# A fused attention and expert kernel: the first stage and the first units in another order

## The chip, the cores and the metric

The kernel runs on one core of a Trainium2 chip. The metric is the device time of one execution in microseconds; the times given are medians of several. A core has TensorE (PE, and PEld for its weight loads), VectorE (DVE), ScalarE (ACT), GpSimd (POOL) and SyncE (SP), which issues most of the DMAs. Each engine works through its own list of instructions in order, and they meet only at semaphores.

## The reference

Eight sequences of 256 tokens by 256 features go through two blocks. The first is a gated (mLSTM-like) attention with 8 heads, in which keys and values are both the context; the second a soft mixture of 16 experts. In short:

```
q = layernorm(x);  k = v = ctx                       # per sequence: 256 x 256, 8 heads of 32
i, f = [q,k,v] @ Wi + bi, [q,k,v] @ Wf + bf
cs = cumsum(logsigmoid(f));  D = exp(cs_i - cs_j + i_j - rowmax), j <= i
C = (q_h k_h^T) * D / tau;  h = C v_h / (max(|sum C|, exp(-rowmax)) + 1e-6)
x = x + groupnorm_per_head(h) * gn_w + gn_b
xn = layernorm(layernorm(x)) * gamma + beta
logits = (xn / |xn|) @ (mu / |mu|_over_features) * scale
dispatch = softmax over tokens;  combine = softmax over slots
out = x + combine @ (gelu(dispatch^T xn @ w1 + b1) @ w2 + b2)
```

`|mu|`, the norm of each of the 256 slot columns, enters late, in `logits`; its squares are summed early in the kernel.

## The kernel before

Everything is hand-ordered: each engine has one block of code, and the calls in it are its order. A sequence is called a unit here (`b`, 0 to 7), and has two halves of 128 tokens (`c`); `v = 2b + c` counts the sixteen halves. Four units share one set of gate rows (group `g`, 0 or 1): 32 rows (unit by head) of 256 tokens.

*First stage.* SyncE loads x and the context. VectorE normalises (`stats`, `norm`), TensorE transposes q and k (`qk_transposes(t)`, L747 and L749), ScalarE copies them out (`qk_copy(t)`), and TensorE multiplies them with the gate weights (`gates(b)`, L761). Once four units are in, ScalarE copies the second half of the sums (`gate_sum`, L548) and VectorE builds the gate rows: `gate_rows_a` (L1167, L1171), after ScalarE's `softplus` `gate_rows_b` (a scan and G, L1184) and `gate_rows_c` (the running maximum M, its negative NM, CM at L1195). `split_rows(g)` splits NM and G into three bf16 parts each (MHL, GHL; L1201 to L1211), which SyncE then moves into single partitions (MROW, GROW).

*Arguments of the decays.* TensorE sums G and NM into PSUM (`args(v, half)`, L836 and L838, from MROW and GROW), and ScalarE takes the exponential (`decay`, L591). For the very first half `args_direct` (L850 to L856) does this in fp32 without MROW and GROW.

*Main loop* over v: `scores(v)` (L872), on VectorE `cmul(v)`, the product of scores and decay (L1286), then `pv` (L920). The first half's tokens reach the second one over a state: GpSimd scales the context (`ev`, L456), `state(b)` (L892), `factor(b)` (L899), and VectorE's `qf(b)` (L1276). `head_means(b)` (L1135, L1140, L1145) gives VM, which GpSimd's `centre(b)` (L362) subtracts from the context; `residual(b)` (L421) adds a vector to x. `recon`, `heads`, `post_a`, GpSimd's `head_rs` (a power, L462) and `post_b` form the group norm, two or three units later.

*Slot norms.* GpSimd squares mu (L444), TensorE sums (`mu_norms`, L777), VectorE floors (`floor_mu`, L1226), GpSimd takes the power, TensorE broadcasts (`mu_factors`, L784) and VectorE scales mu (`unit_mu`, L1233). `rows_transposes(g)` and `token_cols(g)` (L1219, L1220) bring the token factors TT into columns; the first of them shares PSUM bank 5 with the broadcast norms, and so waits for them before:

```
def token_cols(g):
    dve.wait_ge(rowsT_ps, g + 1)
    if g == 0:
        dve.wait_ge(mu_bc, 1)
```

After the loop come the logits, softmaxes and experts, which the change leaves alone.

## Time and profile before

| | |
|---|---|
| median of 3 runs | 186.16 us (185.81 to 187.54) |
| the profiled execution | 185.77 us, its span 184.0 us |
| busy: PE, DVE, ACT, POOL | 164.1, 139.5, 96.3, 91.3 us |
| stretch 119 to 150 us: PE, DVE, ACT busy | 29.41, 18.92, 21.71 of 31.00 us |
| stretch 69.3 to 77.5 us: PE, DVE busy | 8.08, 8.03 of 8.20 us |
| granted clock of TensorE | 0.50 in each microsecond from 46 to 52; 0.50 from 26 to 28; 1.00 in most others |
| POOL idle before its power of unit 3 (at 84.09 us) | 1.44 us |

The span reaches from the first to the last instruction of the profiled execution. Busy times of engines overlap; a stage is set by the engine that is full there, or by a wait from one to the next. The granted clock is 1.00 at 2.4 GHz and 0.50 at 1.2 GHz.

### The profile page before, as it was taken

To read this page: it belongs to the slowest core of one execution; us is meant where nothing else is said; L and a number is where in the kernel's file an instruction comes from. 1 tells how busy PE (TensorE), PEld (TensorE's weight loads), DVE (VectorE), ACT (ScalarE), POOL (GpSimd) and SP (SyncE) were. 2 spreads that over 40 slices of the span, in tenths; PEclk is the share of its full clock that TensorE was granted. 3 is DMA by queue.
4 is the path that set the end of the run, shared out by engine and by line. 5 is a ranking of instruction groups with operands and counts; after the bars stand their busy time and mean duration, and the time that the engine had idled before them with its cause. 6 is when DMAs were issued, how large, how long until landed. Compare 5 with 4: busy or idle time off the path is not lost.

```text
span 184.0 us, 4471 instructions
## 1 busy us (share of the span) xinstructions
PE 164.1 (89%) x1651; PEld 119.8 (65%) x1651; DVE 139.5 (76%) x348; ACT 96.3 (52%) x247; POOL 91.3 (50%) x129
## 2 busy tenths in 40 slices
PE   6889889986999999999999967899799978699993
PEld 2466546643676766767677855789699757476681
DVE  6689995899998899999999978958735711365643
ACT  8736642254446546667676468869758652500000
POOL 5455564774806979897595972743304340000000
PEclk9999978999579999999999999999999999999999
DMA  4899690000110000000001900000000000003324
GB/s 119 258 312 348 83 202 19 1 11 3 25 36 10 5 5 6 4 6 3 4 0 29 202 4 0 4 0 0 0 0 4 2 0 4 0 0 115 117 74 154
DMA packets 14101, 9.97 MB, mean 54 GB/s; under 512 B 5480, under 2 KB 14064, under 8 KB 14080
## 3 DMA queue, kind: packets, MB, share of 16 engines
q1 hardware_dynamic: 14048, 9.68, 19.8%
q8 instruction: 13, 0.21, 0.5%
q14 instruction: 8, 0.07, 0.1%
q10 hardware_dynamic: 32, 0.01, 0.0%
HBM read 7.39 MB, written 2.10 MB: 52 GB/s over the span
## 4 chain that ended last, share of the span: by engine, by line
PE 39%; DVE 37%; issue 9%; POOL 4%; ACT 4%; SPq 3%; DMA 2%; ACTq 0%; POOLq 0%; DVEq 0%
PE PS L1103 8%; PE PS L1009 6%; DVE W L1286 4%; PE PS L1091 4%; PE PS L963 4%; DVE D L1286 4%; DVE NRM L1316 3%; DVE QKT L1352 3%; DVE ST L1329 2%; PE PS L1074 2%; DMA X<-in_x 2%; DVE SS L1357 2%; DVE Q L1158 2%; DVE QKT L1345 2%; POOL SM L462 2%
## 5 line engine op out<-in xcount | busy, mean ns | idle before, releaser
L462 POOL TENSOR_TENSOR SM<-SM,neghalf 128x16 f32<-128x16 f32 x8 | 23.5, 2933 | 7.9 <-DVE SM L1308 7.9
L963 PE MATMUL PS<-MU,QKT 128*128 128x256 f32 x64 | 15.3, 381 | 0.7 <-ACT QKT L643 0.6
L591 ACT ACTIVATE D<-PS 128x512 f32<-128x512 f32 x16 | 9.4, 596 | 12.3 <-PE PS L838 10.2
L1103 PE MATMUL PS<-QKT,VE 128*128 128x256 f32 x64 | 14.6, 384 | 0.0
L513 POOL TENSOR_SCALAR QKT<-QKT,DR 128x256 f32<-128x256 f32 x16 | 7.5, 479 | 14.2 <-DVE DR L1366 14.1
L421 POOL TENSOR_TENSOR X<-X,GNB 128x512 f32<-128x512 f32 x8 | 11.2, 1398 | 6.3 <-PE PS L872 6.3
L1103 PEld LDWEIGHTS PS<-QKT,VE 128*128 128x128 f32 x64 | 11.9, 190 | 2.7 <-DVE QKT L1452 1.2
L872 PE MATMUL PS<-QKT 32*128 32x128 f32 x256 | 12.1, 306 | 1.7 <-DVE W L1286 1.7
L963 PEld LDWEIGHTS PS<-MU,QKT 128*128 128x128 f32 x64 | 11.8, 190 | 2.6 <-issue 1.1
L591 ACT ACTIVATE W<-PS 128x512 f32<-128x512 f32 x16 | 9.6, 598 | 7.4 <-PE PS L838 7.0
L872 PEld LDWEIGHTS PS<-QKT 32*128 32x128 f32 x256 | 9.0, 193 | 6.2 <-issue 2.3
L836 PE MATMUL PS<-late,identb 128*128 128x512 bf16 x30 | 11.7, 390 | 1.5 <-ACT W L591 0.7
L1462 DVE SCALAR_TENSOR_TENSOR QKT<-PS,RCI,Q 128x256 f32<-128x256 f32 x16 | 7.0, 479 | 7.9 <-PE PS L1103 7.9
L1361 DVE TENSOR_REDUCE DM<-PS 128x2 f32<-128x512 f32 x8 | 5.5, 688 | 9.1 <-PE PS L975 9.1
L541 ACT COPY QKT<-PS 128x512 f32<-128x512 f32 x16 | 8.5, 592 | 7.5 <-PE PS L749 7.5
L937 PE MATMUL PS<-RP,HOME 128*128 128x132 f32 x64 | 12.0, 312 | 0.1
L838 PE MATMUL PS<-MROW,GROW 128*128 128x512 bf16 x30 | 11.7, 391 | 0.0
L362 POOL TENSOR_TENSOR VE<-C,VM 128x248 f32<-128x248 f32 x16 | 10.2, 654 | 2.5 <-DVE VM L1145 2.5
L1009 PE MATMUL PS<-QKT 128*128 128x256 f32 x48 | 11.4, 379 | 0.0
L937 PEld LDWEIGHTS PS<-RP,HOME 128*128 128x128 f32 x64 | 8.8, 197 | 3.3 <-issue 3.3
L616 ACT COPY HB<-PS 128x272 f32<-128x272 f32 x16 | 6.1, 387 | 8.0 <-PE PS L940 6.8
L1286 DVE TENSOR_TENSOR D<-PS,D 128x1024 f32<-128x1024 f32 x8 | 9.7, 1218 | 0.5 <-PE PS L872 0.5
(181 smaller groups left out, 440.6 us busy)
## 6 DMA issues: line engine op xcount, KB each, us to landing
X<-in_x SPq DMA_DIRECT2D x8, 256.0 KB, 4.2
C<-in_ctx SPq DMA_DIRECT2D x16, 128.0 KB, 3.8
W<-in_L_ffn_w SPq DMA_DIRECT2D x4, 512.0 KB, 8.0
out<-QKT SPq DMA_DIRECT2D x7, 256.0 KB, 2.1
MROW<-MHL SPq DMA_DIRECT2D x24, 4.0 KB
MU<-in_L_ffn_mu SPq DMA_DIRECT2D x1, 256.0 KB, 5.6
B2R<-in_L_ffn_b SPq DMA_DIRECT2D x16, 16.0 KB, 1.6
out<-QKT SPq DMA_DIRECT2D x2, 128.0 KB, 1.8
```

What stands on the lines that cost most here:

```text
L362: pool.tensor_tensor(VE[:, NC * b + c, :, 0:HD - 1], CX[c][:, b].rearrange("p (h v) -> p h v", h=H)[:, :, 0:HD - 1], VM[:, NC * b + c].uns ...
L421: pool.tensor_tensor(xb, xb, GNB[:].unsqueeze(1).to_broadcast([P, NC, D]), ALU.add).then_inc(xb_sb, 1)
L462: pool.tensor_tensor(SM[:, u, 4], SM[:, u, 3], neghalf[:], ALU.pow).then_inc(gn_rs, 1)
L591: act.activation(DEC[b % 2][:, c, half:H:2, :], PS[:, arg_bank(v, half), :].rearrange("p (h i) -> p h i", h=HPC), ACT.Exp).then_inc(dec_sb, 1)
L836: pe.matmul(PS[:, bank, :].rearrange("p (j i) -> p j i", j=HPC), identb[:], late[:].unsqueeze(1).to_broadcast([P, HPC, P]), start=True, st ...
L838: pe.matmul(PS[:, bank, :].rearrange("p (j i) -> p j i", j=HPC), GROW[:, b % 2, half, c * P:(c + 1) * P], MROW[:, b % 2, HPC * half:HPC * ...
L872: mm = pe.matmul(PS[:, r, hh * P:(hh + 1) * P], QKT[rows, v, DC + hh, :], QKT[rows, v, hh, :], start=True, stop=True)
L937: pe.matmul(PS[:, bank, hh * HW:(hh + 1) * HW], HTS[:, b % 2, c, hh, :], RP[:, hh].rearrange("p r x -> p (r x)"), start=True, stop=True)
L963: mm = pe.matmul(PS[:, 1, c * ES:(c + 1) * ES], XNT[:, b % 2, k, c * P:(c + 1) * P], MU[:, k], start=(k == 0), stop=(k == DC - 1))
L1009: mm = pe.matmul(PS[:, 5, k * ES:(k + 1) * ES], xnb(b)[:, c, k * P:(k + 1) * P], ED[:, b % 2, c], start=(c == 0), stop=(c == NC - 1))
L1103: mm = pe.matmul(PS[:, 4 + b % 2, c * D:(c + 1) * D], ECT[:, b, k, c * P:(c + 1) * P], SO[:, b % 4, k], start=(k == 0), stop=(k == EC - 1))
L1286: dve.tensor_tensor(d, PS[:, 0:HPC, 0:DC * P], d, ALU.mult).then_inc(c_sb, 1)
```

## The change

On ScalarE the slot squares follow the copy of unit half 13 (they were GpSimd's), copies 14 and 15 stand between the two first decays, and `gate_sum(1)` and `softplus(1)` have moved around them. On TensorE `args_direct(0)` stands ahead of the transposes 14 and 15, gates(6) and gates(7) behind scores(0), and `mu_factors` behind the first `pv`. The token rows of group 0 go to PSUM bank 2 instead of 5, and `token_cols(0)` no longer waits for the norms. SyncE sends MROW for units 0 and 1 in one transfer for each part, and also GROW of unit 0, which was ScalarE's. VectorE's `gate_rows_a(1)`, `unit_mu` and four of the head means move to later places, and GpSimd's `centre` with them.

```diff
-        ROWT = [(5, 0), (0, DC * P)]
+        ROWT = [(2, DC * P), (0, DC * P)]
...
+            for a in range(NS):
+                sp.wait_ge(split, 2 * a + 1)
+                sp.dma_start(MROW[a:a + 1], MHL[0:2 * H, 0, a, :]).then_inc(rows_in[0], 16)
+            sp.wait_ge(split, 2 * NS)
...
-                for k in range(2 if b else 0):
+                for k in range(2):
                     hk = slice(H * (b % GB) + HPC * k, H * (b % GB) + HPC * k + HPC)
                     sp.dma_start(GROW[NS:KR, b % 2, k, :], GHL[hk, b // GB]).then_inc(rows_in[b % 2], 16)
...
-            pool.wait_ge(mu_in, 16)
-            pool.tensor_tensor(MUQ, MU[:], MU[:], ALU.mult).then_inc(musq, 1)
...
                     ev(b + 2)
                     residual(2 * b)
-                    centre(b + 3)
+                    if b == 0:
+                        centre(3)
                     residual(2 * b + 1)
+                    if b == 1:
+                        centre(4)
                 if b == 2:
+                    centre(5)
                     residual(4)
-                    centre(5)
...
-                    if b == 3:
+                    if b == 4:
                         centre(7)
...
+            def mu_squares():
+                act.wait_ge(mu_in, 16)
+                act.activation(MUQ, MU[:], ACT.Square).then_inc(musq, 1)
...
-            for t in range(10, NT):
+            for t in range(10, 14):
                 qk_copy(t)
+            mu_squares()
             token_rows(0)
...
-            act.wait_ge(rows_one, 1)
-            act.wait_ge(split, 2 * NS)
-            for k in range(2):
-                act.dma_start(GROW[NS:KR, 0, k, :], GHL[HPC * k:HPC * k + HPC, 0]).then_inc(rows_in[0], 16)
+            decay(0, 0)
+            qk_copy(14)
+            qk_copy(15)
+            decay(0, 1)
             gate_sum(1)
-            decay(0, 0)
-            decay(0, 1)
             decay(1, 0)
             decay(1, 1)
+            softplus(1)
...
             args_direct(0)
-            gates(NB - 1)
+            qk_transposes(14)
+            qk_transposes(15)
             rows_transposes(0)
-            mu_factors()
             args_direct(1)
             scores(0)
+            gates(6)
+            gates(7)
+            args(1, 0)
             state(0)
             factor(0)
-            args(1, 0)
             args(1, 1)
...
             split_rows(0)
+            token_cols(0)
             head_means(0)
             head_means(1)
-            token_cols(0)
-            gate_rows_a(1)
-            unit_mu()
...
                 if b == 0:
+                    gate_rows_a(1)
                     qf(0)
                     head_means(2)
...
                     head_means(3)
-                    head_means(4)
                 if b == 1:
-                    head_means(5)
                     gate_rows_c(1)
...
-                if 1 <= b < 3:
-                    head_means(b + 5)
+                if b == 0:
+                    unit_mu()
+                if b == 1:
+                    head_means(4)
+                    head_means(5)
+                if 2 <= b < 4:
+                    head_means(b + 4)
```

The order of TensorE at the end of the first stage. Before, from the gates of unit 6 (which follow transposes 14 and 15) to the first scores (L872):

```order
L761 MATMUL PS<-QKT,WZ 32x256 x8
L850 MATMUL PS<-late,identb 128x512
L852 MATMUL PS<-ident,G 128x512
L856 MATMUL PS<-NM,ident 128x128 x4
L761 MATMUL PS<-QKT,WZ 32x256 x8
L1018 MATMUL PS<-ident,ROWS 128x32 x3
L784 MATMUL PS<-ident,MUR 128x128 x2
L850 MATMUL PS<-late,identb 128x512
L852 MATMUL PS<-ident,G 128x512
L856 MATMUL PS<-NM,ident 128x128 x4
L872 MATMUL PS<-QKT 128x128 x8
```

In the changed kernel, from the slot sums to the first scores (L884):

```order
L789 MATMUL PS<-ones,NRM 128x1 x4
L861 MATMUL PS<-late,identb 128x512
L863 MATMUL PS<-ident,G 128x512
L867 MATMUL PS<-NM,ident 128x128 x4
L759 MATMUL PS<-ident,Q 128x128 x2
L761 MATMUL PS<-ident,C 128x128 x2
L759 MATMUL PS<-ident,Q 128x128 x2
L761 MATMUL PS<-ident,C 128x128 x2
L1030 MATMUL PS<-ident,ROWS 128x32 x3
L861 MATMUL PS<-late,identb 128x512
L863 MATMUL PS<-ident,G 128x512
L867 MATMUL PS<-NM,ident 128x128 x4
```

The first arguments now come directly behind the slot sums, and both gate groups (16 matmuls) and the norm broadcast have left the way to the first scores.

The order of VectorE around the first product (L1286). Before, from the means of unit 1 on:

```order
L1135 TENSOR_REDUCE VM<-C 128x8 x2
L1140 SCALAR_TENSOR_TENSOR VM<-C,VM 128x8 x2
L1145 TENSOR_SCALAR VM<-VM 128x16
L1219 COPY TT<-PS 128x32
L1220 TENSOR_SCALAR TT<-PS 128x2x32
L1167 SCALAR_TENSOR_TENSOR GT<-PS,BG,JNK 64x256
L1171 SCALAR_TENSOR_TENSOR JNK<-GT 32x256
L1233 SCALAR_TENSOR_TENSOR MU<-MU,SCL,PS 128x256 x2
L1286 TENSOR_TENSOR D<-PS,D 128x1024
L1276 TENSOR_TENSOR QF<-QKT,PS 128x256
```

In the changed kernel, from the last split on (the product is L1298):

```order
L1227 TENSOR_TENSOR GHL<-RES,GHL 32x256
L1233 COPY TT<-PS 128x32
L1234 TENSOR_SCALAR TT<-PS 128x2x32
L1151 TENSOR_REDUCE VM<-C 128x8 x2
L1156 SCALAR_TENSOR_TENSOR VM<-C,VM 128x8 x2
L1161 TENSOR_SCALAR VM<-VM 128x16
L1151 TENSOR_REDUCE VM<-C 128x8 x2
L1156 SCALAR_TENSOR_TENSOR VM<-C,VM 128x8 x2
L1161 TENSOR_SCALAR VM<-VM 128x16
L1298 TENSOR_TENSOR D<-PS,D 128x1024
L1183 SCALAR_TENSOR_TENSOR GT<-PS,BG,JNK 64x256
L1187 SCALAR_TENSOR_TENSOR JNK<-GT 32x256
```

The token columns stand ahead of the means, the second gate rows behind the first product, and the scaling of mu is gone from here (it follows `qf(1)`).

## Rows read from the trace of the kernel before

**Rows 1.** The page: the chain that ended last, by engine

```profile
PE 39%; DVE 37%; issue 9%; POOL 4%; ACT 4%; SPq 3%; DMA 2%; ACTq 0%; POOLq 0%; DVEq 0%
```

**Rows 2.** Stretches: length, busy us of PE, PEld, DVE, ACT, POOL, clock, DMA

```profile
22.00:34.80 12.80, 11.64 (x113) 7.61 (x109) 10.15 (x32) 3.64 (x8) 7.69 (x19) 0.87 0.43 89
...
43.60:53.00 9.40, 8.14 (x82) 5.56 (x83) 9.02 (x20) 2.55 (x6) 4.45 (x5) 0.64 0.11 24
```

**Rows 3.** Timeline of VectorE, first stage: start, us, instruction, idle before and releaser

```profile
21.55 1.08 DVE L1184 TENSOR_TENSOR G<-GT,RES 32x256 f32<-32x256 f32 x1
...
23.59 0.41 DVE L1195 TENSOR_TENSOR CM<-RES,M 32x256 f32<-32x256 f32 x1
...
27.32 0.41 DVE L1211 TENSOR_TENSOR GHL<-RES,GHL 32x256 bf16<-32x256 f32 x1
...
30.28 0.17 DVE L1145 TENSOR_SCALAR VM<-VM 128x16 f32<-128x16 f32 x1
32.20 0.19 DVE L1219 COPY TT<-PS 128x32 f32<-128x32 f32 x1 [1.74 <-PE PS L784]
...
34.80 1.22 DVE L1286 TENSOR_TENSOR D<-PS,D 128x1024 f32<-128x1024 f32 x1 [0.53 <-PE PS L872]
```

**Rows 4.** Timeline of VectorE, units 0 to 3

```profile
37.04 0.24 DVE L1140 SCALAR_TENSOR_TENSOR VM<-C,VM 128x8 f32<-128x8 f32 x2
...
39.31 1.32 DVE L1140 SCALAR_TENSOR_TENSOR VM<-C,VM 128x8 f32<-128x8 f32 x2
...
60.29 0.42 DVE L1276 TENSOR_TENSOR QF<-QKT,PS 128x256 f32<-128x256 f32 x1 [0.89 <-PE PS L899]
...
61.77 1.22 DVE L1286 TENSOR_TENSOR W<-PS,W 128x1024 f32<-128x1024 f32 x1
```

**Rows 5.** Groups of VectorE, 34.8 to 53.0 us: busy us, mean ns

```profile
L1140 DVE SCALAR_TENSOR_TENSOR VM<-C,VM 128x8 f32<-128x8 f32 x10 | 3.0, 340 | 0.2
L1145 DVE TENSOR_SCALAR VM<-VM 128x16 f32<-128x16 f32 x5 | 2.8, 558 | 0.2
```

**Rows 6.** Timeline of GpSimd: slot squares, a residual, a power

```profile
20.88 1.47 POOL L444 TENSOR_TENSOR NRM<-MU 128x512 f32<-128x512 f32 x1
...
39.26 1.27 POOL L421 TENSOR_TENSOR X<-X,GNB 128x512 f32<-128x512 f32 x1
...
59.48 2.92 POOL L462 TENSOR_TENSOR SM<-SM,neghalf 128x16 f32<-128x16 f32 x1 [0.53 <-DVE SM L1308]
```

**Rows 7.** Timeline of TensorE, first stage

```profile
24.37 0.44 PE L747 MATMUL PS<-ident,Q 128*128 128x128 f32 x2 [0.85 <-DVE Q L1158]
...
30.08 1.07 PE L761 MATMUL PS<-QKT,WZ 128*32 128x256 f32 x16
...
31.93 0.38 PE L850 MATMUL PS<-late,identb 128*128 128x512 bf16 x1
...
33.99 0.73 PE L872 MATMUL PS<-QKT 32*128 32x128 f32 x16
```

**Rows 8.** Timeline of TensorE, scores(3), scores(6) and scores(8)

```profile
44.86 0.73 PE L872 MATMUL PS<-QKT 32*128 32x128 f32 x16 [1.66 <-DVE W L1286]
...
60.19 0.73 PE L872 MATMUL PS<-QKT 32*128 32x128 f32 x16
...
68.13 0.73 PE L872 MATMUL PS<-QKT 32*128 32x128 f32 x16
```

**Rows 9.** Timeline of ScalarE: copies 10 to 13, the second decay

```profile
19.75 2.11 ACT L541 COPY QKT<-PS 128x512 f32<-128x512 f32 x4
...
34.10 0.60 ACT L591 ACTIVATE D<-PS 128x512 f32<-128x512 f32 x1 [1.89 <-PE PS L856]
```

**Rows 10.** Timeline of SyncE: the six MROW issues of units 0 and 1

```profile
25.01 5.08 SPq L332 DMA_DIRECT2D MROW<-MHL  x6
```

**Rows 11.** DMA issues: count, KB each, median us from issue to landing

```profile
W<-in_L_ffn_w SPq DMA_DIRECT2D x4, 512.0 KB, 8.0
...
B2R<-in_L_ffn_b SPq DMA_DIRECT2D x16, 16.0 KB, 1.6
```

More of the change, by code:

```diff
@@ L272, in xnb, with row_loads @@
             return XN[:, b] if b < 6 else XNQ[:, b - 6]
+        def row_loads(b):
+            return {0: NS + 2, 1: 2}.get(b, NS + 2) + (row_loads(b - 2) if b >= 2 else 0)
         SOB = [2, 3, 0, 1]
@@ L328, in _ @@
                     sp.wait_ge(arg_ps, 4 * (b - 1))
-                for a in range(NS):
-                    if b % GB == 0:
-                        sp.wait_ge(split, 2 * NS * (b // GB) + 2 * a + 1)
+                for a in range(NS if b >= 2 else 0):
+                    if b == GB:
+                        sp.wait_ge(split, 2 * NS + 2 * a + 1)
                     sp.dma_start(MROW[a:a + 1, b % 2], MHL[hb, b // GB, a, :]).then_inc(rows_in[b % 2], 16)
-                if b == 1 or b == GB:
-                    sp.wait_ge(split, 2 * NS * (b // GB + 1))
-                for k in range(2 if b else 0):
+                if b == GB:
+                    sp.wait_ge(split, 2 * NS * 2)
+                for k in range(2):
                     hk = slice(H * (b % GB) + HPC * k, H * (b % GB) + HPC * k + HPC)
@@ L692, in _ @@
                     decay(v + 2, 1)
-                if v == 0:
-                    softplus(1)
                 if c == 0 and b >= 4:
@@ L782, in mu_factors @@
                 pe.wait_ge(mu_rs, 1)
+                pe.wait_ge(rowsT_sb, 2)
+                pe.wait_ge(dec_sb, 4)
                 for e in range(EC):
@@ L819, in _ @@
             mu_norms()
-            qk_transposes(14)
-            qk_transposes(15)
-            gates(6)
             def args(v, half):
@@ L828, in args @@
                 if (c == 0 and half == 0) or k == 2:
-                    pe.wait_ge(rows_in[b % 2], 16 * (NS + 2) * (b // 2 + 1))
+                    pe.wait_ge(rows_in[b % 2], 16 * row_loads(b))
+                if k == 2:
+                    pe.wait_ge(rows_one, 1)
                 if k == 3:
                     pe.wait_ge(rowsT_sb, 2)
-                    pe.wait_ge(mu_step, DC)
                 else:
@@ L864, in scores @@
                     pe.wait_ge(row_step, 1)
+                    pe.wait_ge(rowsT_sb, 2)
                 else:
@@ L934, in recon @@
                 if b == 0 and c == 0:
-                    pe.wait_ge(dec_sb, 4)
+                    pe.wait_ge(mu_step, DC)
                 for hh in range(2):
@@ L1044, in _ @@
                     recon(b - 1, c)
+                if v == 0:
+                    mu_factors()
                 if v + 2 < NT:
@@ L1214, in token_cols @@
                 dve.wait_ge(rowsT_ps, g + 1)
-                if g == 0:
-                    dve.wait_ge(mu_bc, 1)
                 cols = slice(GH * g, GH * g + GH)
```

## The prediction

> **What bounds the kernel now.** I read the chain of waits first. By engine it is split almost evenly between TensorE and VectorE [rows 1], so one total says nothing; the stages do. The stretches show three: a first stage (to about 34.8 us) in which neither engine is full [rows 2], units 0 to 2 (to about 61.8), and from about 119 us one where TensorE alone is near its length (small table above). The change touches only the first two. From there on every engine does the same instructions in almost the same order, so the question is: how much earlier does unit 3 start, and does that lead survive to the end?
>
> The timeline of VectorE through the first stage and units 0 to 2 [rows 3, 4] shows an engine that hardly ever rests. Its pauses are 1.74 us before `token_cols(0)` (it waits for the broadcast of the slot norms), 0.53 us before the first product `cmul(0)`, and 0.89 us before `qf(3)`. So 3.16 us of idle time in 41 us. But many of its busy microseconds are stretched: the same pair of head-mean instructions takes 0.24 us at 37.04 and 1.32 us at 39.31, and that is where GpSimd runs a residual (39.26 to 40.53) [rows 6]. TensorE waits for VectorE at 44.86 (1.66 us, scores(3)) and then works at the low clock: the granted clock of 43.60 to 53.00 is 0.64, a mixture of 1.2 and 2.4 GHz [rows 2, 8]. VectorE had work in that time anyway. I therefore treat VectorE as the engine whose ledger decides, and TensorE as the check.
>
> **The ledger of VectorE, up to `cmul(6)`.** Before, `cmul(6)` (first product of unit 3) starts at 61.77 [rows 4]. Between 20.4 us and there the change removes no VectorE instruction; it moves `head_means` so that at `cmul(6)` one of the eight is still to come (the seventh is done, the eighth follows `qf(4)`). It costs the same later, so it cancels. What does not cancel is idle time and stretching:
>
> 1. *Slot squares on ScalarE.* The squares run on GpSimd from 20.88 for 1.47 us [rows 6], and beside them VectorE's `G` takes 1.08 us where an op of the same 32x256 shape and kind takes 0.41 (the `GHL` row) [rows 3]. Gone: 0.67 us, and everything VectorE does afterwards comes that much earlier. ScalarE pays one activation over 128x512; its decays over as many elements take 0.60 us [rows 9]. ScalarE's copies 10 to 13 end at 21.86 [rows 9] and the squares on GpSimd ended at 22.35, so the new ones, at 22.4, are no later and I cost this at nothing. If that cover were gone, `mu_norms` would come later and with it `floor_mu`, which stands in VectorE's queue ahead of the splits: one for one.
>
> 2. *First arguments ahead of the late gates, `token_cols(0)` without the norm broadcast.* Walk with the new order. `NM` is ready at about 22.9 (`CM`, behind it, started at 23.59 [rows 3], now 0.67 earlier) and the slot sums at 23.5 (0.85 us of idle time in front of 24.37 [rows 7]); `args_direct(0)` takes 2.06 us (31.93 to 33.99) [rows 7], so 25.6. Transposes 14 and 15 take 1.0 us (they began at 24.37), 26.6; the row transposes 0.3; `args_direct(1)` 2.06, so 29.0; scores(0) 0.7, so 29.7; the second decay 29.6. VectorE, meanwhile: the splits ended at 27.73, now 27.1; `token_cols(0)` 0.25; two head means 2.75 (27.7 to 30.45); so it reaches `cmul(0)` at 30.1 instead of 34.80 [rows 3]. Both pauses, 1.74 and 0.53, go. What is late next is VectorE itself, by 0.4 us.
>
> 3. *New pauses behind `cmul(0)`.* The gate rows of the second group need gates(6), gates(7): one takes 1.0 us net at the full clock (30.08 to the next start) [rows 7], two 2.0, so 31.7, then ScalarE's copy 0.37: 32.05. `cmul(0)` ends at 31.3: pause 0.75. Behind this wait stand `qf(0)` and head_means(2), and TensorE's state(0) waits for the first gate row (it shares bank 7). `qf(0)` follows factor(0): another 0.45. The eight waiting matmuls of state(0) hold args(1,1) and scores(1), but `cmul(1)` is separated from them by head_means(2). Later, `post_b(0)` follows GpSimd's power (2.92 us [rows 6]) behind `post_a(0)`, with 0.35 us less in between. In all +1.55, against 0.89 that goes at `qf(3)` because TensorE is no longer late. Idle: 3.16 to 1.55, a gain of 1.6.
>
> 4. *Head means spread out.* In 34.8 to 53.0 the ten L1140 are 3.0 us busy against five undisturbed pairs of 0.24; the five L1145 are 2.8 us against 5 x 0.17 [rows 3 to 5]. Stretch: 1.8 + 1.95 = 3.75 us. In the new order I find three encounters again: head_means(3) against residual(0), about 1.1; `NM` against residual(3), 0.6; head_means(5) against centre(4), 0.5. So 2.2 instead of 3.75: a gain of 1.5. The bounds are 0 (spread out, but meeting GpSimd as often) and 3.75.
> What a page says to this: the Trainium skill, "GPSIMD Engine Reference", section "Key points", has GpSimd share its SBUF interfaces with VectorE and contend with its two-input and two-port instructions. By this rule, the trace agrees (1.32 beside 0.24 us), and it would also say that `unit_mu`, which reads PSUM as its second input, is not held where it moves; I have counted it so.
>
> 5. *Row transfers.* SyncE issued six MROW rows in 5.08 us [rows 10]; three joined ones wait for the same splits and are issued by about 27.5, the GROW pair for unit 0 by 28.9, instead of by ScalarE at the same time. The landing of small rows isn't in the trace; the nearest is B2R, 1.6 us, and the far bound the 8.0 us of the large W [rows 11]. With 1.6 they are there at 30.5, and args(1,0) wants them at 31.7: nothing, with 1.2 us of cover. That the joined rows are twice as large I cost at nothing, too. ScalarE saves 1.9 us of issuing, ahead of decays that waited for TensorE anyway: nothing.
>
> 6. *GpSimd's order* (`centre` later than `residual`, the last one a unit later): the seven products on it are the same. centre(7) moves behind the power of unit 4, where GpSimd idled 1.44 us, for its 1.3: nothing.
>
> Sum: 0.67 + 1.6 + 1.5 = 3.8 us. **Does the lead survive?** TensorE's own rhythm is 7.94 us for each unit (60.19 to 68.13) and needs no wait on VectorE [rows 8]. At the full clock its scores(6) would stand at about 53, 7 us earlier than now, so it doesn't limit; VectorE is full through units 3 to 7 and carries its lead. The TensorE stretch after 119 us is released by VectorE and simply starts earlier. The profiled execution took 185.77 us, 0.39 under the median of the three (186.16). 185.8 - 3.8 = 182.0, and with the 0.4: **182.4 us**.
>
> **Rivals.**
> - *The low clock moves onto the path.* Before, it fell in the first stage too (0.87 over 22.00 to 34.80 [rows 2]), after a pause of TensorE. If it falls while the first arguments run, their 5 us of matmuls take up to 2 us longer, of which 0.4 is covered, and units 0 to 2, with TensorE working closer behind VectorE, give back a bit less than hoped: lead 2.4 to 2.8, time 183.4 to 183.8. For it: pauses remain at 22.2 and behind scores(3). Against: the pauses are shorter. Chance 0.17. The Trainium skill, "TensorE: Matmul & The Clock Gate", section "What's actually happening", calls the throttled state the default, released by activity; by it, filling TensorE's pause at 23.5 would take one fall away and add up to 1.4 us to the gain, which I haven't counted.
> - *The first product is no earlier in effect.* The early `cmul(0)` is followed by waits for gates, copy and factor, and head means meet GpSimd as before. Left: 0.67, and the 0.89 at `qf(3)`: 1.6 us, time 184.6. For it: the wait chain gates, ScalarE, VectorE, state(0) is new. Against: even then the 2.27 us in front of `cmul(0)` would have to be paid back wholly. Chance 0.12.
> - *More than I count*: no encounters with GpSimd and no new pause, 0.67 + 3.16 + 3.75 = 7.6, time 178.6; half of the extra is about 180.3. Chance 0.07.
> - *Slower: the row transfers come late.* args(1,0) stands in TensorE's queue ahead of state(0), factor(0) and scores(1). If the MROW and GROW rows landed later than 30.5 + 1.2, each microsecond goes through TensorE to `cmul(1)`. It cancels the gain at a landing of 6.6 us (1.6 + 1.2 + 3.8), and at the 8 us of the large loads the kernel is 1.4 us slower; a TensorE that pauses that long may then run at 1.2 GHz, as it did behind its 1.66 us wait from 46 to 52 us (small table), which is 3 us of work lost. That gives 188 to 191. Against: the small B2R transfers take 1.6. Chance 0.04.
>
> The remaining 0.60 is my forecast, 181.2 to 183.6.
>
> **How the numbers follow.** A measurement of this kernel can tell about 1% (1.9 us) from no change. Faster by over 1% is below 184.3: 0.60 + 0.17 + 0.07, less a little for the upper edge of the second: 0.82. Within 1%: 0.13. Slower: 0.05. The range leaves out the slow case and the far end of the case of 7.6 us: 180.0 to 185.0.
>
> **What would show it.** Right: `cmul(0)` at 30 to 31 us, led to by VectorE's own head means and not by TensorE; `G` at 0.4 us; no wait of 1.7 us before `token_cols(0)`; `cmul(6)` at 56.5 to 57.5; the last three stages as long as before. The pauses at the second gate rows and `qf(0)` should be 0.4 to 0.8 us each. Wrong: a wait of TensorE at args(1,0) for a DMA; a granted clock of 0.5 between 24 and 31 us; more than 3 us of stretch in the head means; or a VectorE that waits for TensorE in units 3 to 7, which would say that the ledger was kept for the wrong engine.

## The result, and the profile of the changed kernel

The changed kernel takes 184.85 us (median of 20 runs, 183.86 to 186.07); the kernel before, run beside it, 186.32 us (20 runs). The ratio is 0.9918, with a 95% interval of 0.9896 to 0.9939: faster by 0.8%, or 1.5 us. The forecast was 3.8 us. The direction was right, the size less than half.

The profiled execution is the slowest of the 20: 186.07 us, span 184.3, because TensorE fell to the low clock once, at about 70 us (below). A second profile of the same kernel (the run after_again among the experiments, 183.86 us, span 182.1) has the full clock throughout and, up to that fall, the same times within 0.05 us when both are counted from the first gate-row instruction.

The chain that ended last, by engine, in the changed kernel. It has moved from VectorE towards TensorE [rows 1]; in the second profile, at the full clock, it is 45% and 31%:

```profile
PE 48%; DVE 29%; issue 7%; ACT 4%; POOL 4%; SPq 3%; DMA 2%; ACTq 0%; POOLq 0%; DVEq 0%
```

The same stretches as in [rows 2], and a third (the columns are the same; the clock is the third number from the end). The two low clocks of before are gone; the new one is in unit 4:

```profile
22.00:34.80 12.80, 11.58 (x137) 7.71 (x128) 11.30 (x33) 5.26 (x12) 8.12 (x20) 1.00 0.44 89
43.60:53.00 9.40, 8.35 (x125) 5.93 (x118) 9.16 (x22) 5.53 (x14) 5.04 (x7) 1.00 0.17 27
69.50:77.00 7.50, 7.48 (x80) 5.26 (x80) 6.75 (x17) 2.75 (x8) 3.44 (x2) 0.57 0.01 3
```

VectorE's timeline, first stage and start of unit 0 (answers to [rows 3]):

```profile
22.07 0.41 DVE L1200 TENSOR_TENSOR G<-GT,RES 32x256 f32<-32x256 f32 x1
...
27.17 0.41 DVE L1227 TENSOR_TENSOR GHL<-RES,GHL 32x256 bf16<-32x256 f32 x1
27.51 0.17 DVE L1233 COPY TT<-PS 128x32 f32<-128x32 f32 x1
...
30.33 0.48 DVE L1161 TENSOR_SCALAR VM<-VM 128x16 f32<-128x16 f32 x1
30.73 1.21 DVE L1298 TENSOR_TENSOR D<-PS,D 128x1024 f32<-128x1024 f32 x1
32.50 0.48 DVE L1183 SCALAR_TENSOR_TENSOR GT<-PS,BG,JNK 64x256 f32<-64x256 f32 x1 [0.56 <-ACT JNK L557]
...
34.24 0.42 DVE L1288 TENSOR_TENSOR QF<-QKT,PS 128x256 f32<-128x256 f32 x1 [0.55 <-PE PS L911]
```

`G` takes 0.41 us instead of 1.08. The token columns (27.51) wait for nothing, and the first product `cmul(0)` starts at 30.73, led to by the head means. Behind it stand the two new pauses, for the second gate rows and for `qf(0)`.

VectorE's timeline further on. The first of these four, a pair of head means that takes 0.24 us undisturbed, was held before too (1.32 in [rows 4]). The other three were not: before, `NM` took 0.28, the last but one of the second splits 0.41 and this head norm (`NRM`) 0.68.

```profile
37.62 1.33 DVE L1156 SCALAR_TENSOR_TENSOR VM<-C,VM 128x8 f32<-128x8 f32 x2
...
45.08 1.18 DVE L1208 TENSOR_SCALAR NM<-M 32x256 f32<-32x256 f32 x1
...
53.18 1.38 DVE L1226 TENSOR_TENSOR MHL<-RES,MHL 32x256 bf16<-32x256 f32 x1
...
60.01 1.10 DVE L1328 TENSOR_TENSOR NRM<-HB,SM 128x512 f32<-128x512 f32 x1 [0.43 <-POOL SM L468]
```

GpSimd's timeline, what it did beside them (L429 is `residual`, the x2 is residual 2 and 3; L462 is `ev`, the scaling of the context):

```profile
37.58 1.27 POOL L429 TENSOR_TENSOR X<-X,GNB 128x512 f32<-128x512 f32 x1
...
43.00 3.12 POOL L429 TENSOR_TENSOR X<-X,GNB 128x512 f32<-128x512 f32 x2
...
52.97 1.31 POOL L429 TENSOR_TENSOR X<-X,GNB 128x512 f32<-128x512 f32 x1
...
59.94 0.62 POOL L462 TENSOR_TENSOR EK<-C,TT 128x256 f32<-128x256 f32 x1
```

The head means now meet fewer of GpSimd's passes. `NM`, the second splits and the head norm meet them instead: `NM` and the split a residual, this head norm an `ev`, and the head norm of the next unit (1.36 us at 68.80 in the second profile) a residual.

**Where the lead goes.** Starts of VectorE's products in us, counted from the first gate-row instruction (20.39 in the trace before, 20.33 in the second profile of the changed kernel), since everything ahead of it is alike but for up to 1 us by run:

| product | cmul(0) | cmul(4) | cmul(6) | cmul(8) | cmul(12) | cmul(15) |
|---|---|---|---|---|---|---|
| before | 14.41 | 32.61 | 41.38 | 48.89 | 65.69 | 76.47 |
| changed | 9.81 | 28.63 | 37.44 | 47.33 | 63.59 | 74.59 |
| lead | 4.60 | 3.98 | 3.94 | 1.56 | 2.10 | 1.88 |

From `cmul(15)` to the end it is about 87.2 us in both. The lead at `cmul(0)` is the forecast one (4.7). That at `cmul(6)` contains 1.13 us of head means that are only put off, so 2.8 are left of the forecast 3.8, and unit 3 takes another 1.25.

**The ledger, closed.** The table adds up VectorE from the first gate-row instruction to `cmul(15)`: each instruction from its start to the start of the next, less the pause printed there. What is left after the pauses is called occupied; where it grows for the same instructions, they are stretched. The column "changed" is the second profile. Two more kernels stand in it for later: one (e3) is the changed kernel with the head means left where they were; the other (e10) is the kernel before with a full clock.

| us | before | e10 | e3 | changed | changed less before |
|---|---|---|---|---|---|
| length | 76.47 | 75.66 | 76.00 | 74.59 | -1.88 |
| pauses | 3.16 | 0.96 | 1.74 | 1.58 | -1.58 |
| occupied | 73.31 | 74.70 | 74.26 | 73.01 | -0.30 |
| of it `G` (2) | 1.70 | 1.71 | 0.78 | 1.02 | -0.68 |
| head means (8) | 13.32 | 13.43 | 12.84 | 11.57 | -1.75 |
| `NM` (2) | 0.42 | 0.41 | 1.31 | 1.32 | +0.90 |
| splits `MHL<-RES`, `GHL<-RES`, `MHL<-RES,MHL` (6) | 2.25 | 3.92 | 3.92 | 3.92 | +1.67 |
| `NRM` (5) | 4.24 | 4.67 | 4.66 | 5.31 | +1.07 |
| `QKT<-QKT,SS,BET` | 4.89 | 4.88 | 4.91 | 3.86 | -1.03 |
| all the rest | 46.49 | 45.68 | 45.84 | 46.01 | -0.48 |

Steps 1 and 3 of the prediction (0.67 and 1.6) are there almost to the digit. Step 4 had everything else 1.5 us shorter; it is 0.4 us longer (the -0.30 of occupied time, less the -0.68 of `G`), although the head means themselves are 1.75 us shorter.

### The profile page after: what moved, and what is told of

The parts are those of the page before. It is cut to its first block, busy times and chain, and to the rows that moved or that the text cites. A ratio compares the mean times of both kernels' runs of the same rounds, so it can differ in the third digit from the quotient of the medians.

```text
span 184.3 us, 4467 instructions
## 1 busy us (share of the span) xinstructions
PE 162.8 (88%) x1651; PEld 119.4 (65%) x1651; DVE 139.9 (76%) x348; ACT 97.0 (53%) x248; POOL 89.9 (49%) x128
## 4 chain that ended last, share of the span: by engine, by line
PE 48%; DVE 29%; issue 7%; ACT 4%; POOL 4%; SPq 3%; DMA 2%; ACTq 0%; POOLq 0%; DVEq 0%
PE PS L1119 8%; PE PS L1021 6%; PE PS L1107 4%; PE PS L975 4%; DVE D L1298 3%; PE PS L884 3%; DVE W L1298 2%; PE PS L949 2%; DMA X<-in_x 2%; PE PS L847 2%; PE PS L932 2%; PE PS L1090 2%; DVE VM L1151 2%; DVE SS L1369 2%; DVE QKT L1364 2%
## 5 line engine op out<-in xcount | busy, mean ns | idle before, releaser
L884 PE MATMUL PS<-QKT 32*128 32x128 f32 x256 | 12.1, 305 | 3.9 <-DVE D L1298 2.5
L884 PEld LDWEIGHTS PS<-QKT 32*128 32x128 f32 x256 | 9.0, 193 | 8.6 <-DVE D L1298 4.9
L429 POOL TENSOR_TENSOR X<-X,GNB 128x512 f32<-128x512 f32 x8 | 11.7, 1462 | 0.0
L1298 DVE TENSOR_TENSOR W<-PS,W 128x1024 f32<-128x1024 f32 x8 | 9.7, 1216 | 0.8 <-PE PS L884 0.8
```

The source lines that it names most:

```text
L429: pool.tensor_tensor(xb, xb, GNB[:].unsqueeze(1).to_broadcast([P, NC, D]), ALU.add).then_inc(xb_sb, 1)
L884: mm = pe.matmul(PS[:, r, hh * P:(hh + 1) * P], QKT[rows, v, DC + hh, :], QKT[rows, v, hh, :], start=True, stop=True)
L1298: dve.tensor_tensor(d, PS[:, 0:HPC, 0:DC * P], d, ALU.mult).then_inc(c_sb, 1)
```

## The experiments

Ratios are against runs of the kernel before on the same chip, each with its 95% interval.

**Which part does it?** Four kernels put one part on the kernel before or take one from the changed kernel.

*The squares alone.* The kernel before with this, and nothing else of the change:

```diff
-            pool.tensor_tensor(MUQ, MU[:], MU[:], ALU.mult).then_inc(musq, 1)
...
+                act.activation(MUQ, MU[:], ACT.Square).then_inc(musq, 1)
```

> The kernel before with one edit: the slot squares run on ScalarE between copies 13 and 14 (copies 14 and 15 and the token rows follow). Step 1 of the prediction by itself. If VectorE's ledger decides, G falls from 1.08 to 0.41 us and the kernel is 0.6 to 0.7 us faster (ratio 0.996 to 0.997). Rival: in the first stage VectorE then only waits longer for TensorE, whose copies 14 and 15 come no earlier, and the time stays within 0.2 us.

184.88 us, ratio 0.9929 (0.9901 to 0.9956): 1.2 to 1.3 us instead of the 0.6 to 0.7 expected, and by itself nearly as good as the whole change. The low clock of the first stage is gone here as well (granted clock 1.00 over 22.00 to 34.80); more on that below.

*The squares back on GpSimd*, in the changed kernel (the reverse of the same edit).

> The changed kernel with the squares back on GpSimd, everything else as changed. If the first stage of the changed kernel is bound by VectorE (its first product follows its own head means), this costs 0.6 to 0.7 us against the changed kernel: about 0.7 us faster than the kernel before instead of 1.5. Rival: lead won in the first stage is used up later anyway, in unit 3, and the kernel stays at 1.3 to 1.5 us faster.

184.59 us, ratio 0.9923 (0.9893 to 0.9952). Here the squares began 0.05 us ahead of the scan and not behind it, so it was the scan that was held (1.53 instead of 0.68 us) and `G` took 0.41. `cmul(0)` is 0.86 us later than in the changed kernel, `cmul(15)` 0.48; in the medians nothing of it is to be seen. The rival came, not the expected cost of 0.6 to 0.7 us.

*No spreading*: the changed kernel with the head means and centres where they were before.

```diff
                 if b == 0:
                     head_means(3)
+                    head_means(4)
                 if b == 1:
+                    head_means(5)
                     gate_rows_c(1)
...
-                if b == 1:
-                    head_means(4)
-                    head_means(5)
-                if 2 <= b < 4:
-                    head_means(b + 4)
+                if 1 <= b < 3:
+                    head_means(b + 5)
```

> The changed kernel with head means and centre in the places of the kernel before. Theory A (encounters of VectorE and GpSimd are only traded: 3.75 us of them in the head means before, as many in NM, the second splits and post_b after): within 0.5 us of the changed kernel. The prediction's step 4: 1.5 us slower than the changed kernel. Theory B (the head means of unit 7, put into unit 3, make TensorE wait 1.45 us at scores(9) and cost more than they give): 0.5 to 1.5 us faster than the changed kernel, 2 to 3 us faster than the kernel before.

185.98 us, ratio 0.9993 (0.9971 to 1.0015): without the spreading the rest is worth nothing that can be measured. Its first product has the full lead (9.82), its `cmul(15)` 0.47 us of it. VectorE's timeline in it, at the second splits, which no residual met in the kernel before:

```profile
54.91 1.25 DVE L1220 CAST MHL<-RES 32x256 bf16<-32x256 f32 x1
56.08 0.68 DVE L1221 CAST GHL<-RES 32x256 bf16<-32x256 f32 x1
56.80 0.71 DVE L1223 TENSOR_TENSOR MHL<-RES,MHL 32x256 bf16<-32x256 f32 x1
```

and GpSimd's, a residual and the two instructions of a centre:

```profile
54.66 1.36 POOL L429 TENSOR_TENSOR X<-X,GNB 128x512 f32<-128x512 f32 x1 [4.04 <-PE PS L881]
55.97 1.26 POOL L370 TENSOR_TENSOR VE<-C,VM 128x248 f32<-128x248 f32 x2
```

*The spreading alone*, on the kernel before.

> The kernel before with only the head means and centre in the new places. The prediction's step 4: 1.5 us faster than before. Theory A (encounters are only traded): within 0.5 us of before. Theory B (unit 3 overfull): 0.5 to 1 us slower than before.

186.19 us, ratio 1.0005 (0.9975 to 1.0035): nothing. Here theory A came, and step 4 did not.

*The changed kernel once more*, for a profile at the full clock.

> The changed kernel once more, for a profile without the stretch of low clock at 70 to 77 us and for a time on the same chip as the next three. Without that stretch VectorE's ledger should run on as it stands at the products of unit 4: last product about 1.6 to 2.0 us earlier than before, counted from the first gate-row instruction; time 1.3 to 1.7 us under before.

184.39 us, ratio 0.9889 (0.9863 to 0.9916). So on top of the rest the spreading is worth 1.4 us in the profiles (`cmul(15)` at 76.00 and 74.59) and 1.4 to 1.9 us by the ratios (0.9993 against 0.9918 and 0.9889); without the rest it is worth nothing. The 1.5 us of step 4 stand between these two, so one of them agrees with it by luck: what the spreading gives depends on where GpSimd's passes happen to fall.

*The first arguments alone*: the kernel before with the reordering of TensorE, ScalarE and SyncE and the earlier token columns, squares on GpSimd, no spreading.

> The kernel before with the reordering of TensorE, ScalarE and SyncE and the earlier token columns alone (step 2 of the prediction); the slot squares stay on GpSimd and the head means and centres stay in their places of before. The output is the reference's. If the ledger of VectorE holds (theory A: what is gained early is paid back in encounters with GpSimd that only change place), the first product starts about 3.7 us earlier than before (4.6 in the changed kernel, less about 0.9 for the held G), and by cmul(15) 0 to 0.5 us of it is left, as in the run without the spreading: 185.8 to 186.5 us, a ratio of 0.997 to 1.001. If the reordering is worth what the ledger's idle time alone says (theory B: 1.6 us, and the rest of the changed kernel's edits cost something), it is 184.7, ratio 0.991.

186.05 us, ratio 1.0004 (0.9971 to 1.0037). `cmul(0)` starts at 10.68 instead of 14.41, `cmul(15)` at 76.30 instead of 76.47. A first product that is 3.7 us earlier buys nothing that can be measured, as theory A had it.

**Is GpSimd the cause?** In both kernels the residual is cut from 512 columns to one. The rest of that addition is left out, so x lacks `gn_b` and the output is not the reference's:

```diff
-                xb = X[:, NC * b:NC * b + NC, :]
-                pool.tensor_tensor(xb, xb, GNB[:].unsqueeze(1).to_broadcast([P, NC, D]), ALU.add).then_inc(xb_sb, 1)
+                xb = X[:, NC * b, 0:1]
+                pool.tensor_tensor(xb, xb, GNB[:, 0:1], ALU.add).then_inc(xb_sb, 1)
```

> The kernel before with the eight residual additions of the vector gn_b cut to one column of one half (the rest of that addition is left out, so x lacks gn_b). It takes away GpSimd's 1.3 us instructions that VectorE meets. Three head-mean encounters (1.08, 0.97, 0.96 us) and the encounters in units 3 to 5 go. If VectorE's ledger is what sets the time, 3 to 5 us faster than before; if TensorE's rhythm of 7.94 us a unit does, not more than 1 us.

> The changed kernel with the same cut (x lacks gn_b but for one column). Theory A, encounters traded: the changed kernel gains as much by the cut as the kernel before does (within 0.7 us), so it stays 1 to 2 us under e6. The prediction's step 4 (1.5 us fewer encounters in the changed kernel): it gains 1.5 us less by the cut than the kernel before. Rival C, the lead is lost to TensorE's rhythm: both kernels without residuals end at the same time, within 0.5 us.

181.34 us (0.9730, 0.9707 to 0.9754) for the kernel before, 181.85 us (0.9758, 0.9730 to 0.9786) for the changed one. The residuals cost 5.0 us in one and 2.5 in the other. VectorE's instructions are the same, and the ledger to `cmul(15)` puts it down to stretching: occupied time falls from 73.31 to 68.67 us in the kernel before and from 73.01 to 68.92 in the changed one, while the pauses grow (3.16 to 3.38, and 1.58 to 2.91). Without the residuals the change is worth nothing: rival C of the expectation came, and the prediction had no place for it.

*One encounter moved by hand*: `head_means(7)` from beside a residual into the gap where VectorE waits for the power.

```diff
+                if b == 3:
+                    head_means(7)
                 cmul(NC * b + 1)
...
-                if 2 <= b < 4:
-                    head_means(b + 4)
+                if b == 2:
+                    head_means(6)
```

> The changed kernel with the head means of unit 7 between the first product of unit 3 and post_b(0), instead of behind qf(4). VectorE waits 0.43 us there for GpSimd's power and then meets ev(4) (NRM 1.10 instead of 0.68 us). Theory D (the wait for the power and the crowded unit 3 lost 0.8 us or more of the lead): 0.7 to 1.0 us faster than the changed kernel, and TensorE's wait before scores(9) shorter. Rival: the same work in unit 3 either way, within 0.3 us.

184.19 us, ratio 0.9892 (0.9868 to 0.9917), the same as the changed kernel (184.39), not 0.7 to 1.0 us better. `cmul(8)` is 0.8 us earlier and `cmul(15)` 0.25: what one move wins is mostly gone by then.

**Residuals placed on purpose.** GpSimd's residuals and centres are made to wait until VectorE comes to something that reads PSUM. This needs waits on counts that VectorE raises anyway, and GpSimd's order changes with them: residual(0) goes ahead of the loop, residuals 3 to 7 come at least a unit later, and the late norms stand ahead of them. So it is the new places and the waits together that are measured. Part of the edit:

```diff
                 if b == 0:
                     ev(2)
                     centre(3)
+                    pool.wait_ge(mu_step, DC)
                     residual(1)
                 if b == 1:
                     ev(3)
+                    pool.wait_ge(row_step, 13)
                     residual(2)
+                    pool.wait_ge(v_mean, 6)
                     centre(4)
                 if b == 2:
+                    pool.wait_ge(split, 4 * NS)
                     centre(5)
...
+                    if b < NB - 1:
+                        pool.wait_ge(xn_sb, NC * (b - 2))
```

> The changed kernel with GpSimd's residuals and centres each held back until VectorE has reached an instruction that reads PSUM (a product cmul or a factor), which GpSimd does not hold in any trace of this case; nothing is left out and every other engine's order is that of the changed kernel. Theory A (the lead was paid back in encounters): most of the stretch of VectorE goes that stands in units 0 to 4 (residuals held NM, second splits, norms and head means for 0.4 to 1.2 us each); cmul(8) starts 1 to 2.5 us earlier than in the changed kernel, relative to the first gate row, and the kernel takes 182.0 to 183.4 us, ratio 0.977 to 0.984 against before. Theory C (TensorE's work was only moved into the units, and TensorE sets their pace): VectorE's stretch goes and turns into waits for TensorE at the factors and products, cmul(15) is at most 0.5 us earlier, and the time is 184.0 to 184.6, ratio 0.988 to 0.991. With no residuals at all the changed kernel took 181.85, so less than that is not to be had.

181.58 us (180.95 to 181.70), ratio 0.9765 (0.9732 to 0.9798): 4.3 us better than before and 2.3 to 2.8 us better than the changed kernel (by the ratios), with nothing left out. That is more than the expectation allowed. VectorE's timeline in it, a product, `NM` and the last but one of the second splits; then GpSimd's, the residual beside that product:

```profile
40.19 1.22 DVE L1310 TENSOR_TENSOR W<-PS,W 128x1024 f32<-128x1024 f32 x1
...
45.38 0.28 DVE L1220 TENSOR_SCALAR NM<-M 32x256 f32<-32x256 f32 x1
...
52.20 0.41 DVE L1238 TENSOR_TENSOR MHL<-RES,MHL 32x256 bf16<-32x256 f32 x1
```

```profile
40.35 1.28 POOL L429 TENSOR_TENSOR X<-X,GNB 128x512 f32<-128x512 f32 x1 [0.60 <-DVE MU L1259]
```

The product takes its 1.22 us beside the residual, and the residual its 1.28: neither is held. Not every encounter is gone: `SM<-SM,TT` still takes 1.19 instead of 0.17 us at 77.83, beside a residual. The page's busy time of VectorE says the same in one number, for the same 348 instructions: 139.5 us before (table ahead of the prediction), and then, in the second profile of the changed kernel and in the timed one:

```profile
PE 159.8 (88%) x1651; PEld 117.4 (64%) x1651; DVE 139.3 (76%) x348; ACT 97.2 (53%) x248; POOL 89.6 (49%) x128
```

```profile
PE 161.1 (90%) x1651; PEld 118.5 (66%) x1651; DVE 134.9 (75%) x348; ACT 96.9 (54%) x248; POOL 87.9 (49%) x128
```

The change had taken 0.2 us of stretched work off VectorE, the placing took 4.4. In the ledger to `cmul(15)` the placing takes 4.5 us off the occupied time (73.01 to 68.48) and gives 1.3 back in pauses.

*The same kind of placing on the kernel before*, whose other engines keep their order (residual 2 goes to unit 3 here).

> The kernel before with GpSimd's residuals and centres held back in the same manner as in the run residuals_timed, and nothing else of the change: TensorE, VectorE, ScalarE and SyncE keep their order of before, and the slot squares stay on GpSimd. Nothing is left out. Theory A as it stands after the last run (the encounters with GpSimd are a loss of its own, some 3 us in either kernel, and the change's lead of about 1.5 us stands beside it): the product cmul(8) comes 1.5 to 3 us earlier than before and the time is 182.7 to 184.2 us, ratio 0.983 to 0.991, that is 1 to 2.5 us behind the changed kernel with timed residuals. Rival (both orders run into the same limit as soon as GpSimd is out of the way, as the two runs without residuals suggested with 181.34 and 181.85 us): 181.3 to 182.2 us, ratio 0.976 to 0.980; the change would then be worth nothing beside the timing.

181.57 us (180.58 to 182.39), ratio 0.9779 (0.9736 to 0.9822). The rival that I had written down held: beside the placing, the reordering is worth nothing that can be measured. The ledger shows how it comes out even. Pauses and occupied time to `cmul(15)` are 2.87 + 68.48 = 71.35 in the timed changed kernel and 1.39 + 69.92 = 71.31 here. VectorE's waits in the timed changed kernel (a fifth, of 0.43 us, is for GpSimd's power),

```profile
32.93 0.48 DVE L1195 SCALAR_TENSOR_TENSOR GT<-PS,BG,JNK 64x256 f32<-64x256 f32 x1 [0.65 <-ACT JNK L569]
34.67 0.42 DVE L1300 TENSOR_TENSOR QF<-QKT,PS 128x256 f32<-128x256 f32 x1 [0.65 <-PE PS L923]
...
39.07 0.42 DVE L1300 TENSOR_TENSOR QF<-QKT,PS 128x256 f32<-128x256 f32 x1 [0.56 <-PE PS L923]
...
46.58 0.42 DVE L1300 TENSOR_TENSOR QF<-QKT,PS 128x256 f32<-128x256 f32 x1 [0.58 <-PE PS L923]
```

are for the gates and factors that TensorE now does inside the units. The other order has these instead:

```profile
33.93 1.23 DVE L1301 TENSOR_TENSOR D<-PS,D 128x1024 f32<-128x1024 f32 x1 [0.53 <-PE PS L887]
...
55.34 0.42 DVE L1291 TENSOR_TENSOR QF<-QKT,PS 128x256 f32<-128x256 f32 x1 [0.57 <-PE PS L914]
...
67.63 1.23 DVE L1301 TENSOR_TENSOR D<-PS,D 128x1024 f32<-128x1024 f32 x1 [0.29 <-PE PS L887]
```

The timed changed kernel starts `cmul(0)` 3.15 us earlier (9.82 against 12.97) and is occupied for 1.4 us less, but it has 1.5 us more of pauses.

**Was it the clock?** The kernel before with one more matmul in TensorE's queue, whose result nobody reads, in the pause ahead of the late gates:

```diff
             mu_norms()
+            pe.wait_ge(row_step, 1)
+            pe.wait_ge(ga_sb, 1)
+            warm(1)
             qk_transposes(14)
```

> The kernel before with one more matmul of 512 columns that nobody reads, in TensorE's queue ahead of the late gates, where TensorE pauses at about 23.5 us; nothing is left out. It asks where the gain of the squares alone came from (1.2 to 1.4 us against the 0.67 of the held G). Theory clock: the granted clock over 22 to 34.8 us is 0.95 or more instead of 0.87, the first product comes 0.5 to 1 us earlier, and the kernel takes 185.4 to 185.8 us, ratio 0.995 to 0.997. Theory encounters (the gain came from meeting GpSimd at other places): the clock may rise, but the time is within 0.3 us of before, ratio 0.999 to 1.002; the extra matmul itself takes some 0.3 to 0.9 us in a pause of 0.85, so that at worst the transposes behind it are 0.1 to 0.3 us later.

185.72 us, ratio 1.0002 (0.9977 to 1.0028). The low clock of the first stage is gone. The gate matmuls of unit 6, in TensorE's timeline before and here:

```profile
25.40 1.94 PE L761 MATMUL PS<-QKT,WZ 128*32 128x256 f32 x16
```

```profile
25.75 1.07 PE L761 MATMUL PS<-QKT,WZ 128*32 128x256 f32 x16
```

With the low clock goes the whole pause of 1.74 us of [rows 3], with no reordering: `cmul(0)` is 1.62 us earlier. But the products then meet other residuals (the table's e10 column: the splits +1.67, as in the changed kernel), 0.81 us is left at `cmul(15)`, and in the medians nothing. Theory encounters came, for the time. The squares alone (e1) and this kernel run in step from `cmul(0)` (12.13 against 12.79) to `cmul(15)` (75.03 against 75.66), 0.63 to 0.67 us apart at nearly every product: that is what the squares are worth at an equal clock. By their ratios the two are 1.4 us apart, each with an interval of 0.5 us to either side; why it is so much more than 0.65, these runs do not settle. What does differ in many executions is the clock itself: the mean is at most 0.991 in all 35 executions of the kernel before that ran beside these first variants, and 0.998 or more in 16 of the 20 of the changed kernel. By the run with the filler, that alone buys no measurable time.

**Which engine sets the pace once GpSimd is out of the way?** To the timed changed kernel 2.6 us of matmuls are added for TensorE (six argument pairs done twice), or 3.0 us of reductions for VectorE, in units 4 to 7.

> The changed kernel with timed residuals, and six pairs of argument matmuls (the first half of products 8 to 13) done twice, which adds 6 x 0.44 = 2.6 us to TensorE and nothing to any other engine; the result is the same. If TensorE sets the pace of units 4 to 7, most of it appears: 183.2 to 184.3 us against 181.6. If VectorE sets it, TensorE has some 3 us of slack in 71 and the time is 181.4 to 182.3.

> The changed kernel with timed residuals, and eight more reductions of the head-mean kind on VectorE, two ahead of each of factor products 4 to 7, into a scratch tile that nobody reads: 8 x 0.37 = 3.0 us more for VectorE and nothing for any other engine. If VectorE sets the pace of units 4 to 7, most of it appears: 183.8 to 184.7 us against 181.6. If TensorE sets it, VectorE's slack takes it up to a third or more: 181.6 to 183.2 us. If both this run and the one with more work for TensorE are slower by most of what was added, the two engines are bound to each other in these units, each waiting for the other in turn, and neither alone is the limit.

181.61 us (0.9771, 0.9734 to 0.9808) with more for TensorE: nothing of the 2.6 us shows in the median, and 0.9 us of it at `cmul(15)` of the profiled execution. With more for VectorE, 183.30 us (median of the five executions at a clock above 0.99; ratio 0.9847, 0.9806 to 0.9888): 1.7 of the 3.0, or 1.4 by the ratios. This falls between the two cases of the expectation (183.8 and more, 183.2 and less); the profiled execution ran at a mean clock of 0.66, so this kernel has no rows here. About half of what is added to VectorE shows and little or nothing of what is added to TensorE. In these units of the timed kernel VectorE is the tighter engine, though not the only limit. The same was not tried on the changed kernel itself.

## Why the prediction was wrong, and where it was right

**Step 1, squares on ScalarE (0.67):** right for `G`: 0.41 us, 0.68 in the ledger, 0.65 at an equal clock. That the squares alone also took the low clock out of the first stage was not foreseen.

**Step 2, first arguments earlier (`cmul(0)` at 30.1, both pauses gone):** right as a sum, 4.60 us of lead against 4.7 (together with step 1). One reason in it was incomplete. The 1.74 us pause was not the queue's alone: it hung on the low clock of the stage, and one filler matmul removed it too.

**Step 3, new pauses (3.16 to 1.55):** right as a sum, 1.58 us. The parts were 0.58, 0.57 and 0.43 at the second gate rows, `qf(0)` and the power, against 0.75, 0.45 and 0.35. But it stands against a before at the low clock. Against one at the full clock (pauses 0.96) the change lengthens the pauses by 0.6 us.

**Step 4, head means spread out (+1.5, bounds 0 to 3.75): this is the step that failed.** It gave -0.4. The term that was mis-sized is the stretch left in the new order, 2.2 us from three encounters. The three came, at about 1.1, 0.9 and 0.4 us (I had 1.1, 0.6 and 0.5), and the head means are 1.75 us shorter. What I put at nothing, without a reason, is every other instruction. Steps 1 to 3 move all of VectorE's work against GpSimd's program, which goes on by its own waits, many of them for TensorE's scores. The second splits (+1.67) and `NRM` (+1.07) came to stand beside GpSimd's residuals, centres and `ev`. The run without the spreading shows this by itself: its pauses are 1.42 us fewer than before, but its occupied time is 0.95 us more though `G` is 0.92 shorter, so 1.87 us of new stretch came with steps 1 to 3. The spreading then won back 1.4 us in the changed kernel and nothing on the kernel before. The lower bound of 0 was wrong as well. It assumed that the worst is to meet GpSimd as often as before; the kernel can also meet it more often, as it did here.

**Steps 5 and 6, row transfers and GpSimd's order (nothing):** the transfers held. args(1,0) starts at 31.88 right behind the gates, with no wait for a DMA, and the rival that rested on it did not come. GpSimd's new order was moved only together with the head means, so no run prices it by itself; that GpSimd's order is not nothing, the placed residuals show with 4.3 us.

**Does the lead survive?** I said yes, from `cmul(6)` on. It does from `cmul(8)` on (1.56, then 1.88 at `cmul(15)`); unit 3 takes 1.25 us first, by the wait for the power (0.43), the held `NRM` (0.42 more than undisturbed) and head means that moved into it and are held by 0.3. `cmul(6)` stood at 57.77 in the second profile, outside the 56.5 to 57.5 of the prediction. That TensorE would not limit is supported by the timed kernel, where 2.6 us of extra matmuls do not show in the median; in units 3 to 7 of the changed kernel VectorE has no pause for TensorE up to `cmul(15)`.

**The rivals.** The time fell nearest to *first product no earlier in effect* (184.6), with a chance of 0.12; but its mechanism did not come: it had the gain paid back by pauses, and the head means held as before, while the pauses are those of step 3 and the head means 1.75 us shorter. That its number is near is luck. The low clock did fall later once, behind the 1.45 us wait for `cmul(8)`, in the profiled execution (mean clock 0.978); three more of the 20 have 0.991, at 184.54 to 184.85 us, no slower than the rest. The row transfers and the far gain (7.6 us) did not happen; the latter's stretch of 3.75 us was there to be had in the main, by placing GpSimd's work (4.5 us less occupied time).

## What to carry to other kernels

Where two engines hold each other up, a reordering of one of them is not costed by counting the encounters of the old trace: each earlier start slides the whole of its program against the other's, and the encounters come back at other instructions. Place the other engine's work first (here: GpSimd's passes over SBUF beside VectorE's products that read PSUM, by waits on counts that exist already, or later), which was worth 4.3 us here in either order, and judge reorderings after that. A pause in a trace should also be asked what it is made of: if a stretch at the low clock feeds it, take the ledger once more with that clock at full before crediting a reordering with it.

## What the runs showed of the hardware

**The price of an encounter, and who pays.** A VectorE instruction of 0.17 to 0.4 us that meets a GpSimd pass over SBUF ends at most 0.3 us after that pass: 1.33 us beside a residual of 1.27, 1.18 and 1.38 beside others. Held were instructions with two SBUF inputs and small ones with a single one (`NM`, the casts). The products that read PSUM took 1.20 to 1.23 us in every trace here, beside residuals or not, and each of the head means' reductions 0.40 to 0.42. The Trainium skill, "GPSIMD Engine Reference", section "Key points", has GpSimd contend for shared SBUF interfaces with VectorE instructions in a two-port mode or with two SBUF inputs; for the instructions with two inputs the traces agree, and the products, with one, are outside that rule. One kind of GpSimd instruction does not fit it: beside the power of 2.9 us nothing was held. `Q<-NRM,X`, with two SBUF inputs, took its undisturbed 0.69 us inside a power in all 15 traces, and 1.64 or 1.65 us beside a residual in nine of them. Which of the two is held can turn on 0.05 us. In the kernel before, GpSimd's squares start 0.04 us behind VectorE's scan (20.84), are held themselves (1.47 us) and then hold `G`. In the timed kernel before they start 0.05 us ahead of it: VectorE's timeline, then GpSimd's,

```profile
21.41 1.52 DVE L1196 TENSOR_TENSOR_SCAN RES<-ones,RES 32x256 f32<-32x256 f32 x1
22.97 0.41 DVE L1199 TENSOR_TENSOR G<-GT,RES 32x256 f32<-32x256 f32 x1
```

```profile
21.36 1.03 POOL L444 TENSOR_TENSOR NRM<-MU 128x512 f32<-128x512 f32 x1
```

and now the squares take their own 1.03 us, `G` its 0.41, and the scan 1.52 instead of 0.68.

**The clock after a pause is not settled by the pause's length.** TensorE's wait in the changed kernel, from its profiled execution and from the second profile:

```profile
69.52 0.73 PE L884 MATMUL PS<-QKT 32*128 32x128 f32 x16 [1.45 <-DVE D L1298]
```

```profile
68.93 0.73 PE L884 MATMUL PS<-QKT 32*128 32x128 f32 x16 [1.45 <-DVE D L1298]
```

The same wait, then 0.57 of the full clock from 69.5 to 77 us in the first (the third stretch above), and in the second:

```profile
68.90:77.00 8.10, 7.89 (x116) 5.49 (x116) 7.93 (x19) 4.92 (x13) 4.03 (x3) 1.00 0.02 5
```

`cmul(15)` is 1.64 us later in the execution that fell. In the kernel before, waits of 0.31 us (ahead of the slot sums) and 0.85 us ([rows 7]) came ahead of the fall at 25 us, and the same two waits and the same fall are in the profiles of the spreading alone and of the kernel before without residuals. With the residuals placed, a single wait of 1.46 us at the same spot left the clock at full. TensorE's timeline before, then with the placing:

```profile
22.50 1.02 PE L777 MATMUL PS<-ones,NRM 128*128 128x1 f32 x8 [0.31 <-POOL NRM L444]
```

```profile
25.12 0.44 PE L762 MATMUL PS<-ident,Q 128*128 128x128 f32 x2 [1.46 <-DVE Q L1173]
```

No rule for it follows from these runs.
